# The expert stage of a transformer block: block loops with register waits against the same blocks written out

## The edit

All steps of the expert stage are written out on TensorE, ScalarE and VectorE; the three loops and their register values are gone, and every wait has a constant. NBLK becomes 135. On TensorE one read of the expert number is left per step: the number of block b+1 is read behind gate and up of block b, and is kept until down of block b. The assertion that NBLK is even goes, and the totals at the end of the stage follow the odd number. The same edits on ScalarE and VectorE are shortened here to the loop lines.

```diff
-        NBLK = BLOCKS + 1
+        NBLK = BLOCKS
...
-                    for b in range(4):
-                        step(b, b % 2)
-                    with act.Fori(1, NBLK // 2 - 2) as j:
-                        for u in range(2):
-                            step(2 * j + u + 2, u, j)
-                    for b in range(NBLK - 2, NBLK + 1):
+                    for b in range(NBLK + 1):
                         step(b, b % 2)
                     again_high(act, 0)
-                    step(NBLK + 1, 1)
+                    step(NBLK + 1, (NBLK + 1) % 2)
...
-                    AHEAD_OF_LOOP = 8
-                    for b in range(AHEAD_OF_LOOP):
+                    for b in range(NBLK + 1):
                         step(b, b % 2)
...
-                    with dve.Fori(0, (NBLK - 2 - AHEAD_OF_LOOP) // 2) as j:
-                        for u in range(2):
-                            step(2 * j + u + AHEAD_OF_LOOP, u)
-                    for b in range(NBLK - 2, NBLK + 1):
-                        step(b, b % 2)
                     again_low(dve, 0)
...
-                    def turn_rows(b, u, n, j):
-                        pe.wait_ge(blk_loaded[n], 16 * (j + 1))
-                        if not isinstance(b, int) or b >= 2:
+                    def turn_rows(b, u):
+                        n = b % 4
+                        pe.wait_ge(blk_loaded[n], 16 * (b // 4 + 1))
+                        if b >= 2:
                             pe.wait_ge(bx_low, b - 1)
...
-                    def step(b, u, m, j=None, chosen=None):
-
-                        always = not isinstance(b, int)
-                        if always:
-                            if m not in chosen:
-                                chosen[m] = expert_of(b)
-                            this = chosen[m]
-                        else:
-                            this = expert_of(b) if b < NBLK else None
-                            earlier = expert_of(b - 2) if b >= 2 else None
-                        if always or b < NBLK:
-                            block_gate_up(b, u, this)
-                        if always:
-                            if m - 2 not in chosen:
-                                chosen[m - 2] = expert_of(b - 2)
-                            elif m < 5:
-                                chosen[m + 1] = expert_of(b + 1)
-                            earlier = chosen[m - 2]
...
+                    chosen = {0: expert_of(0)}
+
+                    def step(b, u):
+
+                        if b < NBLK:
+                            block_gate_up(b, u, chosen[b])
+                        if b + 1 < NBLK:
+                            chosen[b + 1] = expert_of(b + 1)
+                        if b + 2 < NBLK:
+                            turn_rows(b + 2, u)
+                        if 1 <= b <= NBLK:
                             turn_hidden(b - 1, 1 - u)
-                        if always or b >= 2:
-                            down(b - 2, u, earlier)
-
-                    turn_rows(0, 0, 0, 0)
-                    turn_rows(1, 1, 1, 0)
-                    step(0, 0, 0)
-                    step(1, 1, 1)
-                    pe.wait_ge(down_low, FCE)
-
-                    with pe.Fori(0, NBLK // 4 - 1) as j:
-                        chosen = {}
-                        for m in range(2, 6):
-                            step(4 * j + m, m % 2, m, j, chosen)
-                    for b in range(NBLK - 2, NBLK + 2):
+                        if b >= 2:
+                            down(b - 2, u, chosen.pop(b - 2))
+
+                    turn_rows(0, 0)
+                    turn_rows(1, 1)
+                    for b in range(NBLK + 2):
+                        if b == 2:
+                            pe.wait_ge(down_low, FCE)
                         if b == NBLK:
                             pe.wait_ge(bx_low, NBLK)
                             again_turn(pe, 0)
-                        step(b, b % 2, b)
+                        step(b, b % 2)
...
-                        eng.wait_ge(blk_stored[n], 16 * (NBLK // 2))
+                        eng.wait_ge(blk_stored[n], 16 * len(range(n, NBLK, 2)))
```

More of the change, by code:

```diff
@@ L170, in sandwich_kernel @@
         R = 4
-        assert NBLK % 2 == 0 and CHUNKS == SEQS
+        assert CHUNKS == SEQS
         phase = ExitStack()
@@ L2265, in hidden_turned, with result @@
                         e.activation(bhT_h[0:REST, u, FULL, :], psum[4][0:REST, FULL * P:(FULL + 1) * P], ACT.Copy).then_inc(bt_high, 1)
-                    def result(b, u, j):
+                    def result(b, u):
                         act.wait_ge(by_full, b + 1)
-                        if not isinstance(b, int) or b >= 2:
-                            act.wait_ge(blk_stored[u], 16 * j)
+                        if b >= 2:
+                            act.wait_ge(blk_stored[u], 16 * (b // 2))
                         e.activation(b_y[:, u, :], psum[5][:, 0:D], ACT.Copy).then_inc(by_read, 1)
@@ L2277, in _ @@
                         e.activation(wd_h[0:fe[n], n, :, :], wd_f[0:fe[n], n, :, :], ACT.Copy).then_inc(down_high, 1)
-                    def step(b, u, j=None):
-                        if not isinstance(b, int) or b < NBLK:
+                    def step(b, u):
+                        if b < NBLK:
                             gate(b, u)
-                        if not isinstance(b, int) or b + 2 < NBLK:
+                        if b + 2 < NBLK:
                             rows_high(b + 2, u)
-                        if not isinstance(b, int) or 1 <= b <= NBLK:
+                        if 1 <= b <= NBLK:
                             hidden_turned(b - 1, 1 - u)
-                        if not isinstance(b, int) or b >= 2:
-                            result(b - 2, u, b // 2 - 1 if isinstance(b, int) else j)
-                    for b in range(4):
-                        step(b, b % 2)
-                    with act.Fori(1, NBLK // 2 - 2) as j:
-                        for u in range(2):
-                            step(2 * j + u + 2, u, j)
-                    for b in range(NBLK - 2, NBLK + 1):
+                        if b >= 2:
+                            result(b - 2, u)
+                    for b in range(NBLK + 1):
                         step(b, b % 2)
                     again_high(act, 0)
-                    step(NBLK + 1, 1)
+                    step(NBLK + 1, (NBLK + 1) % 2)
                 @block.vector
@@ L2415, in turn_hidden @@
                         pe.wait_ge(bh_ready, b + 1)
-                        if not isinstance(b, int) or b >= 1:
+                        if b >= 1:
                             pe.wait_ge(bt_low, b)
@@ L2433, in down @@
                         op.then_inc(by_full, 1)
-                    def step(b, u, m, j=None, chosen=None):
-                        always = not isinstance(b, int)
-                        if always:
-                            if m not in chosen:
-                                chosen[m] = expert_of(b)
-                            this = chosen[m]
-                        else:
-                            this = expert_of(b) if b < NBLK else None
-                            earlier = expert_of(b - 2) if b >= 2 else None
-                        if always or b < NBLK:
-                            block_gate_up(b, u, this)
-                        if always:
-                            if m - 2 not in chosen:
-                                chosen[m - 2] = expert_of(b - 2)
-                            elif m < 5:
-                                chosen[m + 1] = expert_of(b + 1)
-                            earlier = chosen[m - 2]
-                        if always or b + 2 < NBLK:
-                            turn_rows(b + 2, u, (m + 2) % 4, (b + 2) // 4 if j is None else j + (m + 2) // 4)
-                        if always or 1 <= b <= NBLK:
-                            turn_hidden(b - 1, 1 - u)
-                        if always or b >= 2:
-                            down(b - 2, u, earlier)
@@ new lines, in step @@
+                    def step(b, u):
+                        if b < NBLK:
+                            block_gate_up(b, u, chosen[b])
+                        if b + 1 < NBLK:
+                            chosen[b + 1] = expert_of(b + 1)
+                        if b + 2 < NBLK:
+                            turn_rows(b + 2, u)
+                        if 1 <= b <= NBLK:
+                            turn_hidden(b - 1, 1 - u)
+                        if b >= 2:
+                            down(b - 2, u, chosen.pop(b - 2))
```

## The computation

```python
E, K, F = (8, 2, 352)
topk_w, topk_i = jax.lax.top_k(softmax(x @ gate_w.T), K)
topk_w = topk_w / (topk_w.sum(-1, keepdims=True) + 1e-20) * SCALE
g = silu(einsum('td,edf->etf', x, w_gate)) * einsum('td,edf->etf', x, w_up)
y = einsum('te,etd->td', combine, einsum('etf,efd->etd', g, w_down))
y = y + swiglu_mlp(x, sw_gate, sw_up, sw_down)      # shared experts
```

## Baseline

| what | value |
|---|---|
| median of 3 runs | 1888.28 us (1886.03 to 1889.34) |
| span of the profiled execution | 1911.3 us (1911.275), mean granted clock 0.971; it is the only time of this execution that is given |
| PE busy | 1755.3 us (92%) |
| DVE, ACT, POOL busy | 1257.1 (66%), 996.1 (52%), 931.6 us (49%) |
| expert stage on TensorE | from 1177.6 us to about 1688.8 us of the span |

### One profiled run, no edit

The page is one execution under the profiler, slowest core; times in us unless marked ns, Lnnn a source line. Parts: engine busy times, 40 slices in busy tenths (PEclk is TensorE's granted clock), DMA queues, the critical chain, the costliest instruction groups (busy, mean ns, idle before and its releaser), DMA issues.

```text
span 1911.3 us, 41285 instructions
## 1 busy us (share of the span) xinstructions
PE 1755.3 (92%) x13058; PEld 1428.5 (75%) x13059; DVE 1257.1 (66%) x3093; ACT 996.1 (52%) x2315; POOL 931.6 (49%) x1115
## 2 busy tenths in 40 slices
PE   4999999999999999987999992999999999999997
PEld 3666666666666666656888882999999999987886
DVE  7778888888888888767556663433333333348787
ACT  2566676676767767663333332344444444435544
POOL 3455555555555555562576672455555555511101
PEclk8899999999999999997899996999999999999999
DMA  6655655566665555622532213223222222257775
GB/s 120 94 90 79 111 103 105 104 103 112 112 110 99 104 104 92 112 79 77 147 79 77 77 29 43 65 72 84 71 71 71 73 73 71 71 174 185 201 206 103
DMA packets 165317, 188.86 MB, mean 99 GB/s; under 512 B 43985, under 2 KB 123154, under 8 KB 165170
## 3 DMA queue, kind: packets, MB, share of 16 engines
q1 hardware_dynamic: 137794, 142.40, 36.0%
q0 software_dynamic: 25072, 43.67, 9.1%
q10 hardware_dynamic: 2304, 0.93, 0.3%
HBM read 85.00 MB, written 51.00 MB: 71 GB/s over the span
## 4 chain that ended last, share of the span: by engine, by line
PE 65%; DVE 9%; ACT 7%; issue 7%; POOL 4%; SPq 3%; another core or an unknown queue 2%; DMA 1%; ACTq 1%; POOLq 0%; DVEq 0%
PE bank L1617 5%; PE bank L2409 5%; PE bank L498 4%; PE bank L500 4%; PE bank L499 4%; PE bank L2411 4%; PE bank L2410 4%; PE bank L1674 4%; PE bank L1639 3%; PE bank L1619 3%; PE bank L1618 3%; ACT prob L1055 3%; PE bank L2430 2%; PE bank L1661 2%; PE bank L2432 2%
## 5 line engine op out<-in xcount | busy, mean ns | idle before, releaser
L916 POOL TENSOR_SCALAR_AFFINE_SELECT prob<-prob 128x512 f32<-128x512 f32 x256 | 163.4, 638 | 381.0 <-ACT prob L1055 380.8
L1055 ACT ACTIVATE prob<-bank 128x512 f32<-128x512 f32 (+1 forms) x512 | 249.0, 539 | 103.7 <-PE bank L1661 101.1
L2312 DVE TENSOR_TENSOR b_h<-b_h,bank 128x352 f32<-128x352 f32 x136 | 70.9, 521 | 300.5 <-ACT b_h L2260 251.4
L2239 POOL DMA_INDIRECT y_scratch<-b_y,names x136 | 135.6, 997 | 191.9 <-ACT b_y L2271 187.1
L1380 DVE COPY_PREDICATED bank<-from_prev,bank 128x512 f32<-128x512 int32 x192 | 133.1, 693 | 96.0 <-PE bank L1639 92.0
L1383 DVE TENSOR_REDUCE row_max<-bank 128x4 f32<-128x512 f32 x256 | 177.2, 692 | 25.9 <-PE bank L1639 18.4
L2409 PE MATMUL bank<-wgu_h,bxT_h 128*128 x544 | 184.1, 338 | 4.1 <-issue 3.0
L2411 PE MATMUL bank<-wgu_h,bxT_l 128*128 x544 | 176.0, 324 | 0.0
L2410 PE MATMUL bank<-wgu_l,bxT_h 128*128 x544 | 175.8, 323 | 0.0
L2260 ACT ACTIVATE b_h<-bank 128x352 f32<-128x352 f32 x136 | 63.2, 465 | 214.3 <-PE bank L2411 174.6
L2233 POOL DMA_INDIRECT bx<-xn_scratch,names x136 | 133.0, 978 | 77.3 <-issue 38.4
(11 more groups left out here) (349 smaller groups left out, 5244.5 us busy)
## 6 DMA issues: line engine op xcount, KB each, us to landing
kS<-qk_h SPq DMA_DIRECT2D x128, 128.0 KB, 4.0
qS<-qk_h SPq DMA_DIRECT2D x128, 128.0 KB, 5.8
f_y<-y_scratch SPq DMA_DIRECT2D x16, 1024.0 KB, 9.2
x_in<-in_L_attn_x_dram SPq DMA_DIRECT2D x16, 512.0 KB, 6.0
kS<-qk_l SPq DMA_DIRECT2D x64, 128.0 KB, 4.9
qS<-qk_l SPq DMA_DIRECT2D x64, 128.0 KB, 6.7
x_res<-in_L_attn_x_dram SPq DMA_DIRECT2D x16, 512.0 KB, 3.9
out_dram<-x_res SPq DMA_DIRECT2D x16, 512.0 KB, 5.0
```

The lines of the kernel that those rows point to most:

```text
L916: op = e.affine_select(out=own, in_=own, compare_op=ALU.is_gt, fill=0.0, base=0, pattern=[[0, HG], [1, P]], channel_multiplier=-1)
L1055: e.activation(prob[:, u % SLOTS, 2 * hp:2 * hp + 2, 0:w], src[:, :, 0:w], ACT.Exp, scale=SCALE).then_inc(keyed.frees[hp], 1)
L2239: e.indirect_dma_start(out=y_dram, out_offset=bass.IndirectOffsetOnAxis(ap=b_names[:, b, 1:2], axis=0), in_=b_y[:, b % 2, :], in_offset=No ...
```

## A guess before measuring

The prediction took TensorE to be the bound, its array waiting on a sequencer delayed by second expert-number reads. Gains of 11.6 + 0.4 + 0.2 + 3.5 = 15.7 us, scaled to 15.5, gave 1872.8 us, range 1867 to 1884.

## On the chip

The edit saved 0.52% of the run time.

The kernel after takes 1879.28 us (median of 4 runs, 1874.64 to 1881.77), the kernel before 1888.65. The ratio is 0.9948 (95% interval 0.9929 to 0.9966), so 9.8 us less (6.4 to 13.4). Forecast were 15.5 us less, 1872.8. The time lies inside the range of 1867 to 1884, but outside the forecast's own 1870 to 1877. In two later comparisons on other chips the ratio was 0.9933 (0.9908 to 0.9957) and 0.9942 (0.9926 to 0.9958): 12.6 and 11.0 us. One of the six executions behind the last figure took 2390.14 us at a granted clock of 0.648 and is left out of it.

The account below looks back on a forecast made before the run.

Parts of the forecast that it names:

- The sequencer bounds the loop, and the array gets all of it back: Expert-stage loop on TensorE: the array waits for a late sequencer; after the change blocks should come every 3.53 to 3.54 us.
- So the loss is not the branch: block 62 stands right behind it and starts 3.53 us after block 61: TensorE's loop turn: claimed the branch, 208 ns and 33 times, causes none of the 0.39 us lost per round shown.
- second reads: Steps m = 2, 3 of TensorE's loop: a further expert-number read, 304 ns in the load alone, makes the sequencer late.
- 11.6 us for blocks 20 to 131: Steady stretch of the expert stage: gain from removing second reads and loop register work on TensorE, bounds 0 and 13.3 us.
- stall at block 58: Block 58 on TensorE took 4.63 us, 1.1 too many, once; the forecast left it out of the expected gain.
- 0.4 us for the first blocks: Start of the expert stage: 0 for blocks 0 to 14, then 0.4 us gained up to block 20, between 0 and 3.6.
- 3.5 us for the block less: One expert block fewer: saves 3.53 us of TensorE time on the path.
- 0.2 for the end: Written-out blocks 134 and 135, with two reads at the top each: 0.2 us come back together.
- rival 1: TensorE's blocks: stall only partly returned, perhaps because recording lengthens sequencer steps; 4 to 9.5 us gained, 1879 to 1884.5; chance 0.14.
- Rival 3: Names, gathers or scatters: the gain is waited away there, leaving at most the block less; 1885 to 1889 us; chance 0.06.
- Rival 2: TensorE's new code stream: each of 28 to 40 packets of 16 KB stalls it, at 1 us 1901 to 1913; chance 0.06.

Follow-up runs that it names:

- e3: Kernel after, all written out with 135 blocks, but TensorE reads expert numbers where the old loop did (205 reads): 1874.88 us.
- e9: Kernel before with TensorE's loop in 11 rounds of twelve blocks instead of 33 of four, same six reads per four blocks: ratio to before 0.9970.
- e4: Kernel before with loops and 136 blocks, but only the reads behind gate and up kept in TensorE's loop (108 reads remain): 1876.64 us.
- e1: Kernel before, unchanged, profiled a second time: span 1881.5 us for a time of 1883.29 us.
- e6: Kernel before with the third group of names ending at block 45 instead of 55: ratio to before 0.9991.
- e7: Kernel before with the steps of ScalarE and VectorE written out and only TensorE's loop kept, 136 blocks: ratio to before 0.9987.
- e5: Kernel after with the third group of names ending at block 45 instead of 55: 1871.23 us, 0.9903 of before.
- e2: Kernel after, unchanged, run and profiled once more: median 1875.41 us.
- e8: Kernel after with one, two, then three extra unused expert-number reads per step in three stretches: blocks finally every 3.66, 4.23 and 5.02 us.
- e10: Kernel after, unchanged, in a later comparison on one chip: 1878.88 us, ratio to before 0.9942.
- e12: Kernel after with 136 blocks instead of 135: 1881.75 us, ratio to before 0.9953.

## Review

### Why the prediction was right, and where it was not

*The sequencer bounds the loop, and the array gets all of it back: right.* 112 blocks take 395.98 us, the forecast's 3.53 to 3.54 each.

*"So the loss is not the branch: block 62 stands right behind it and starts 3.53 us after block 61": wrong.* This is the step that failed. A late sequencer does not show at the next matmul but when its lead is spent. The turn of the loop had taken its part of the lead ahead of block 62, and block 64 paid. The forecast gave the whole loss to the second reads and none to the turn. In fact turn and reads overdraw the lead together: with the old reads but no turn (e3, and the groups without a turn in e9), or with the turn but half the reads (e4), nothing is lost. Writing the steps out was enough for the 10 us, and the fewer reads brought nothing more. That one read in every step would have been enough with the loop kept is likely but not shown: e4 has three in four steps, the change four. And that the distances came out as forecast, 3.53 to 3.54, was partly luck: the change took away both causes, and only one had been named.

*11.6 us for blocks 20 to 131: some 1.7 too much.* Three other executions of the loop of four take 405.7 to 406.1 us there (e1, e6, e7), so the loss is 9.8 to 10.2. The rest was this execution's own: the stall at block 58 and first rounds of 14.6 us, neither of which came again. The span's 23 us over the median was taken for a property of the recording and merely scaled; it was a warning that the execution was not typical.

*0.4 us for the first blocks: wrong in sign.* That savings up to block 14 are waited away was right, but the names also land later in the kernel after: the gather of block 16 is issued 60.5 us after the first gather, in e1 58.9 us. So block 20 is 1.6 us later by the first gather (table). With shorter waits this reads 2.8 us in favour of the change (e6 and e5). Why stays open: six profiles of written-out code with the old group (after, e2, e3, e8, e10, e12) have 60.0 to 60.7 us there, four with a loop (e1, e4, e7, e9) 58.9 to 59.9, but the first profile of before had 61.3, and e3 reaches block 20 as early as e1. The delay is in SP's own loads: from block 16's names to block 55's they take 44.2 us in e1 and 45.5 in e2.

*3.5 us for the block less and 0.2 for the end: right,* 3.8 together by e1 and e2, 3.5 for the block by e12.

Together: 9.75 + 3.83 - 1.65 = 11.9 us of stage instead of 15.7; the times say 9.8 to 12.6.

*The rivals.* The first time, 1879.28, falls by number among rival 1's 1879 to 1884.5, but not by its mechanism: no stall is left, and nothing shows that the recording lengthens the steps (the recorded execution of e1, 1883.29 us, is the second shortest of its twelve). Rival 3's place was right, and its price was 1.6 us beside the kernel before, 4.5 beside e5, where the wait is gone. Rival 2 is out: q8 moved 116 packets in place of 80, 36 more (28 to 40 were forecast), 34 of them between 1225 and 1650 us, and no distance between blocks 20 and 132 is over 3.54 us.

```profile
q8 instruction: 34, 0.56, 0.5%
```

The Trainium skill (Runtime: NRT & Kernel Launch, section Instruction fetch mechanics) says that crossing into the next 16 KiB of code is mostly hidden. This trace agrees, at 12.5 us of work to a packet (425 us, 34 packets). On the branch the prediction read more than its rows hold: its trace could not disagree, since a loop in which no packet moves says nothing of a branch to code that has to be fetched, and that block 62 is not late does not make the turn free. The loop of twelve blocks (e9) is longer, 3.4 packets by the written-out code's pace: its first round moved four (1170 to 1214 us, below), and the ten further rounds, up to 1647 us, none. So the branch back over more than two packets fetched nothing there, and the two-page window of that section of the Trainium skill is not what this trace shows.

```profile
q8 instruction: 4, 0.07, 0.6%
```

### What to carry to other kernels

Read a sequencer's lead at every step, not the matmul behind a suspect: what takes the lead and what pays can lie two steps apart, and a cost that is shared by two causes goes with either. When an engine gets faster, look for the next pace that is not its own (here a group of loads); moving one group boundary gave another 4.5 us of the stage that the slower kernel could not use. Compare the profiled execution with the timed ones before its rows are turned into a sum.

### What the hardware showed that was not expected

In the written-out code TensorE's sequencer runs 1.8 to 2.0 us ahead of the array (blocks 60 to 65 in e2), in the loop of twelve at most 1.2. That is no property of loops: with half the reads the loop reaches 2.0 (e4), and the written-out code with the old reads falls to 1.0 (e3). A read costs a late sequencer 0.6 to 0.8 us, where its three rows sum to 0.47. Runs of one kernel spread by 0.7% with the clock: the kernel before took 1882.24 us at a mean granted clock of 0.977 and 1895.48 at 0.969. In the profiles of before and after the clock in the blocks is 1.00, so it is lower ahead of or behind them.
